# Reordering the attention front of a cross-attention and mixture-of-experts kernel

## What was changed

On TensorE the first batch's transposes move ahead of both transposed key projections, the second batch's transposes and projection move to the two sides of the first similarity, and the fourth batch's similarity moves behind the first hidden transposes. Idle products are placed at two more points (one and two of them) and write bank 7 instead of bank 5 in the early part. ScalarE's copies follow the new order. VectorE normalises batch 1 before it takes the statistics of batch 2, and takes the first similarity's statistics before the x statistics of batch 3. GpSimd takes the root for similarity 0 ahead of that for the fourth batch of x.

```diff
--- before.py
+++ after.py
@@ -285,13 +285,14 @@
                 if k + 1 < 2 * NF:
                     low_d(k + 1)
 
-            for b in range(B):
+            for b in range(3):
                 root(0, b)
+            root(1, 0)
+            root(0, 3)
             pool.wait_ge(gwhi_ready, 1)
             nc.gpsimd.tensor_tensor(gw_parts[:, :, E:2 * E], gw[:], gw_parts[:, :, 0:E].bitcast(F32), ALU.subtract)\
               .then_inc(gwlo_ready, 1)
             low_gu(0)
-            root(1, 0)
             root(1, 1)
             pool.wait_ge(scaled_ready, 1)
             nc.gpsimd.tensor_tensor(x1[:, 3, :], prob[:, 3, :], xs[:, 3, :], ALU.add).then_inc(x1_ready[1], 1)
@@ -383,18 +384,18 @@
             table_change = {6: lambda: (softmax_exp(2), softmax_exp(3)), 15: lambda: logit_exp(1)}
 
             kv_copy(0)
+            ln_copy(0)
             kvT_copy(0)
-            kvT_copy(1)
-            ln_copy(0)
+            q_copy(0)
+            ln_copy(1)
             act.wait_ge(vec_in, 16)
             nc.scalar.activation(gates[:], vec[:, V_GATES:V_GATES + 2], ACT.Tanh).then_inc(gates_ready, 1)
             nc.scalar.activation(gamma_scaled[:], gamma, ACT.Copy, scale=SIM_SCALE).then_inc(gamma_ready, 1)
-            q_copy(0)
+            kvT_copy(1)
             act.wait_ge(gw_in, 16)
             nc.scalar.copy(gw_parts[:, :, 0:E], gw[:]).then_inc(gwhi_ready, 1)
+            q_copy(1)
             high_gu(0)
-            ln_copy(1)
-            q_copy(1)
             act.wait_ge(shift_ready, 1)
             for t in range(HALF, NT):
                 nc.scalar.activation(ln[:, t, :], xs[:, t, :], ACT.Identity, scale=rstd[:, 0, t:t + 1],
@@ -630,17 +631,16 @@
             x_stats(0)
             normalise(0, 0, 1, xs, ln, ln_ready)
             x_stats(1)
+            normalise(0, 1, 2, xs, ln, ln_ready)
             x_stats(2)
-            normalise(0, 1, 2, xs, ln, ln_ready)
+            sim_stats(0)
             x_stats(3)
             dve.wait_ge(gamma_ready, 1)
-            sim_stats(0)
-            dve.wait_ge(rstd_ready, 4)
-
+            sim_centre(0)
+            dve.wait_ge(rstd_ready, 5)
             nc.vector.scalar_tensor_tensor(shift[:], meanvar[:, 0, HALF:NT, 0], -1.0, rstd[:, 0, HALF:NT],
                                            ALU.mult, ALU.mult).then_inc(shift_ready, 1)
-            sim_centre(0)
-            sim_logits(0, 5)
+            sim_logits(0, 4)
             sim_stats(1)
             sim_centre(1)
             sim_logits(1, 6)
@@ -829,24 +829,26 @@
                 if k >= 2:
                     down(k - 2)
 
-            def keep_warm(n):
+            def keep_warm(n, idle_ps):
 
                 for i in range(n):
-                    last = nc.tensor.matmul(bank[5][:, :], zeros[:, 0:P], zeros[:], start=True, stop=True)
+                    last = nc.tensor.matmul(idle_ps[:, :], zeros[:, 0:P], zeros[:], start=True, stop=True)
                 last.then_inc(warm_done, 1)
 
             pe.wait_ge(zeros_ready, 1)
-            keep_warm(10)
+            keep_warm(10, bank[7])
             pe.wait_ge(ctxw_in, 16)
             project(0)
-            project_transposed(0)
-            project_transposed(1)
             pe.wait_ge(ident_ready, 2)
             transposes(0, lnT_ps, ln, ln_ready, lnT_done)
+            project_transposed(0)
+            keep_warm(1, bank[7])
             query(0)
+            transposes(1, lnT_ps, ln, ln_ready, lnT_done)
             similarity(0)
-            transposes(1, lnT_ps, ln, ln_ready, lnT_done)
+            project_transposed(1)
             query(1)
+            keep_warm(2, bank[7])
             similarity(1)
             pe.wait_ge(kv_ready, 1)
             project(1)
@@ -856,10 +858,10 @@
                 transposes(b, lnT_ps, ln, ln_ready, lnT_done)
             for b in (2, 3):
                 query(b)
-            for b in (2, 3):
-                similarity(b)
-            keep_warm(2)
+            similarity(2)
+            keep_warm(2, bank[5])
             hidden(0)
+            similarity(3)
             hidden(1)
             first_gate(0)
             route(0)
```

## The computation

```python
kv = k_v @ W_k.T + b_k                       # 4 batches of 256 rows, 64 wide
q = einsum('bij,bjd->bid', layernorm(x), kv) # x: 4 x 256 x 256
sim = einsum('bid,bjd->bij', q, kv) * 256 ** -0.5
sim = (sim - mean(sim)) * rsqrt(var(sim) + 1e-6) * ln_gamma + ln_beta
x = x + tanh(g_xattn) * softmax(sim)
h = layernorm(x)
routed = 4 of 16 experts per token, out of 2 of 4 groups, each swiglu 256 -> 128 -> 256
x = x + tanh(g_ffn) * (routed + shared_swiglu(h))
```

## The kernel as it stood

| | |
|---|---|
| median of 3 runs | 189.58 us (189.53 to 194.33) |
| the profiled execution, time | 189.92 us |
| its span | 188.1 us |
| PE busy | 178.7 us, 95% |
| DVE busy | 128.7 us, 68% |
| POOL busy | 122.6 us, 65% |
| ACT busy | 99.3 us, 53% |
| granted TensorE clock, mean | 0.998 |
| chain that ended last, by engine | PE 75%, DVE 9%, ACT 4%, DMA 4%, issue 3%, POOL 3% |

### One profiled run, no edit

The page is one execution under the profiler, slowest core; times in us unless marked ns, Lnnn a source line. Parts: engine busy times, 40 slices in busy tenths (PEclk is TensorE's granted clock), DMA queues, the critical chain, the costliest instruction groups (busy, mean ns, idle before and its releaser), DMA issues.

```text
span 188.1 us, 3252 instructions
## 1 busy us (share of the span) xinstructions
PE 178.7 (95%) x990; PEld 150.1 (80%) x990; DVE 128.7 (68%) x295; ACT 99.3 (53%) x197; POOL 122.6 (65%) x245
## 2 busy tenths in 40 slices
PE   6879699999999899999999999999999999999993
PEld 5645457888888788898888888888888888888892
DVE  2588988998695699975469958655545465655453
ACT  2348826714559754665485645555445545555320
POOL 2263163966893899997547876677777766677410
PEclk9999999999999999999999999999999999999999
DMA  5957400005856257521121003221222212111603
GB/s 160 305 204 189 157 3 0 2 0 165 248 180 162 109 165 235 173 70 51 45 55 34 0 10 113 56 56 59 64 78 69 70 60 56 56 56 56 169 1 112
DMA packets 10349, 18.13 MB, mean 96 GB/s; under 512 B 1821, under 2 KB 3869, under 8 KB 10334
## 3 DMA queue, kind: packets, MB, share of 16 engines
q1 hardware_dynamic: 9408, 16.98, 29.7%
q10 hardware_dynamic: 926, 0.96, 1.9%
HBM read 16.82 MB, written 1.11 MB: 95 GB/s over the span
## 4 chain that ended last, share of the span: by engine, by line
PE 75%; DVE 9%; ACT 4%; DMA 4%; issue 3%; POOL 3%; SPq 0%; DVEq 0%; ACTq 0%; POOLq 0%
PE bank L773 47%; PE bank L819 24%; DMA xs<-x_in 4%; POOL rstd L263 2%; DVE logit L481 2%; DVE stats L444 1%; DVE weighted L531 1%; PE bank L745 1%; POOL w_lo L271 1%; PE bank L786 1%; ACT silu_g L370 1%; PE bank L705 1%; DVE act_lo L519 1%; ACT L370 1%; ACT L348 1%
## 5 line engine op out<-in xcount | busy, mean ns | idle before, releaser
L271 POOL TENSOR_TENSOR w_lo<-w_raw,w_hi 128x128 fp32r<-128x128 f32 x144 | 79.4, 580 | 32.6 <-ACT w_hi L319 32.5
L773 PE MATMUL bank<-hT_hi,w_hi 128*128 128x512 f32 x142 | 56.6, 398 | 0.0
L773 PE MATMUL bank<-hT_lo,w_hi 128*128 128x512 f32 x142 | 56.0, 394 | 0.0
L531 DVE TENSOR_TENSOR weighted<-silu_g,w_row 128x512 f32<-128x512 f32 x30 | 24.4, 814 | 39.8 <-ACT silu_g L370 39.7
L773 PE MATMUL bank<-hT_hi,w_lo 128*128 128x512 f32 x142 | 44.7, 396 | 0.0
L279 POOL TENSOR_TENSOR wd_lo<-w_raw,wd_hi 128x128 fp32r<-128x128 f32 x72 | 34.3, 495 | 7.5 <-ACT wd_hi L325 6.6
L379 ACT CAST act_hi<-act_f 128x512 fp32r<-128x512 f32 (+1 forms) x37 | 22.5, 610 | 30.3 <-DVE act_f L539 21.9
L370 ACT ACTIVATE silu_g<-bank 128x512 f32<-128x512 f32 x36 | 21.4, 595 | 19.7 <-PE bank L773 19.6
L773 PEld LDWEIGHTS bank<-hT_hi,w_lo 128*128 128x128 f32 x142 | 26.7, 188 | 6.3
L773 PEld LDWEIGHTS bank<-hT_hi,w_hi 128*128 128x128 f32 x142 | 26.8, 189 | 5.1
L319 ACT CAST w_hi<-w_raw 128x512 fp32r<-128x512 f32 x36 | 22.2, 617 | 16.4 <-PE bank L773 16.3
(11 more groups left out here) (101 smaller groups left out, 142.2 us busy)
## 6 DMA issues: line engine op xcount, KB each, us to landing
w_row<-weight_rows SPq DMA_DIRECT2D x31, 256.0 KB, 3.3
w_raw<-w_in SPq DMA_DIRECT2D x18, 384.0 KB, 3.9
xs<-x_in SPq DMA_DIRECT2D x3, 256.0 KB, 7.2
out<-x SPq DMA_DIRECT2D x6, 128.0 KB, 2.8
cw<-ctxw_in ACTq DMA_DIRECT2D x1, 276.2 KB
vec<-vecs_in ACTq DMA_DIRECT2D x1, 265.0 KB, 6.8
out<-x ACTq DMA_DIRECT2D x2, 128.0 KB, 1.8
xs<-x_in SPq DMA_DIRECT2D x1, 128.0 KB, 2.6
```

The lines of the kernel that those rows point to most:

```text
L271: nc.gpsimd.tensor_tensor(w_lo[:, k % 2, cols], w_raw[:, n, cols], w_hi[:, k % 2, cols].bitcast(F32), ALU.subtract).then_inc(lo_gu, 1)
L531: nc.vector.tensor_tensor(weighted[:, par, :], silu_g[:, par, :], w_row[:, par, :], ALU.mult)\
L773: last = nc.tensor.matmul(dst, w[:, par, w0 + c * P:w0 + (c + 1) * P], m, start=i == 0, stop=i == len(parts) - 1, skip_group_check=True)
```

## A guess before measuring

The end of the second hidden transposes was taken to set the time: 0.45 us gained, mostly spent by the similarity, 26.95 against 26.94 us. If 0.8 us arrived, some 0.4 us would stay; forecast 189.4 us, range 188.8 to 190.1.

## Measured

The kernel now needs 1.1% more time.

Over 26 runs of each kernel the changed one took a median of 192.78 us (190.11 to 198.38), the one before 190.35 us (189.44 to 198.81). The medians lie 2.4 us apart. The ratio, taken without the outlying executions, is 1.0114, 95% interval 1.0081 to 1.0146: slower by about 1.1%. The profiled execution of the changed kernel took 190.23 us (span 188.4), against 189.92 us (span 188.1) before. So the profile shows 0.3 us of the 2.4 us.

The account below looks back on a forecast made before the run.

Parts of the forecast that it names:

- The granted clock was already full, so they return nothing.: Three extra idle products on TensorE: they fit into waits for copies and gain 0 us, the clock being full.
- The front's sum: Work before the hidden transposes: query 1.0 us earlier, first logits 0.8 us, about 0.45 us reaching the hidden states.
- the 0.45 us that the forecast sent on to the hidden states: ScalarE's copies behind the last normalising: second exponentials start near 19.85 us rather than 20.30, and this gain reaches the hidden states.
- the similarity between the two hidden transposes: Fourth similarity on TensorE: 0.95 us between the hidden transposes, second ending near 26.95 us, front's gain mostly spent.
- From about 30 us the matmul stream is not touched: TensorE's matmuls from about 30 us: almost without a gap, unchanged, so only the second hidden transposes' end counts.
- The strongest way to a slower end: Front gains nothing through a late copy or root, similarity still adds about 0.55 us: 190.1 us; no chance of its own.

Follow-up runs that it names:

- the repeat: The changed kernel measured once more with no edit: six executions, 189.19 us at a mean clock of 1.00 and 192.30 to 193.04 us at 0.982 or 0.973.

## Looking back

### Why the prediction was wrong

**The main cause.** The changed kernel is slower because in most executions TensorE's granted clock falls from 2.4 to 1.2 GHz near 25 us and stays there until about 32 us. In the profile of such an execution the stretch from the first hidden transposes to the route's transposes took 7.71 us instead of 5.10 us, and the whole 192.44 us instead of 190.23 us. In a variant with the fourth similarity put back ahead of the hidden transposes, where one chip gave both kinds, executions with such a fall took 191.78 us and those without 188.80 us (medians). The fall comes from TensorE being left idle ahead of it. The change pulled its early work about 2.1 us forward while the chain of VectorE and ScalarE behind came only 0.7 us forward (0.54 us of this lies in how the two profiles open; between two profiles that open alike the second similarity moved from 14.85 to 13.46 us and the first hidden transposes from 25.28 to 25.31), and it moved a similarity out of the hole: busy TensorE time from 15 to 24 us went from 7.56 to 6.02 us, with waits of 0.62, 0.23, 1.91 and 0.78 us. Counted over all executions:

| kernel | PE busy 15 to 24 us | mean clock 0.970 to 0.982 and the time up | mean clock 0.945 to 0.965 |
|---|---|---|---|
| before (two chips) | 7.56 us | 0 of 46 | 17 of 46 |
| changed (first measurement) | 6.02 us | 20 of 28 | 0 of 28 |
| changed (again) | 5.85 us | 5 of 6 | 0 of 6 |
| changed, similarity put back | 6.24 us | 7 of 12 | 0 of 12 |
| changed, waits filled from 20 us on | 7.82 us | 2 of 12 | 0 of 12 |
| changed, similarity back, waits filled | 8.29 us | 0 of 12 | 0 of 12 |
| before, early waits filled | 7.17 us | 1 of 12 | 0 of 12 |
| before, similarity moved alone | | 2 of 6 | 3 of 6 |

The kernel before also had seven executions at 0.989 to 0.991 and one at 0.561 (297.56 us) among the 46; one execution of the changed kernel (194.29 us) and one with the waits filled from 20 us on (194.00 us) had 0.989, and none of these stands in a column. The busy times are each from one profile, that of the similarity put back from one that fell near 24 us; 7.56 us with 0 of 46 and 7.82 us with 2 of 12 show that their sum alone does not order the kernels. Two pairs of kernels differ in nothing but products of zeros placed in the later waits, and both keep the new order of the front: with the similarity put back the falls went from 7 of 12 to none of 12, and with it left where the change put it from 5 of 6 to 2 of 12. So it is the idleness, not the order. Which of the waits decides stays open, as no run filled one alone.

**"The granted clock was already full, so they return nothing."** This was said of the three added idle products, and it is the step that failed. The prediction took the clock as full and fixed and gave it no term in its sum, neither for the idle products nor for the waits that the change opens. What the runs showed in its place is a fall in 20 of 28 executions that costs between 2.2 and 3.3 us. The clock of 1.00 was one execution's, the profiled one. The kernel before had falls in 17 of 46 later executions, from its early waits for copies (0.68 and 0.46 us, twice each), and the first three times already held one of 194.33 us, where the times of such executions lie (193.8 to 196.7 us). Idle products in those waits took such falls from 9 of 23 to none of 12, and the median from 194.29 to 190.01 us on that chip. So idle products can be worth far more than the wait that they sit in, and a wait that is added can cost more than it lasts. On the Trainium skill's page "TensorE: Matmul & The Clock Gate" (Part 1: The HAM clock gate) the gate judges recent activity in a window that runs freely and does not restart with the kernel, so the same program can switch at other moments. The traces agree: the same changed kernel had 1.00 in one profiled execution and 0.982 in another.

**What the change removed.** The change also took away the early falls, 17 of 46 before and none of 34. How it nets out depends on how often each occurs: on the chip of the first measurement 16 of the 26 times of before were at 190.9 us or below, and the median went up 2.4 us; on the chips of the experiments the kernel before had medians of 193.84 and 194.29 us, and the changed kernel, on the first of them, 192.67 us. The verdict of 1.1% is that of the first measurement, and its ratio leaves the early falls out. Without any fall the change gained nothing either: 190.1 to 190.2 us in three executions, where the sixteen of before up to 190.9 us had a median of 189.7 us; on the chip of the repeat one execution of 189.19 us stands against 188.8 to 189.8 us.

**The front's sum** met the profile at full clock, but in part by luck. Forecast and measured: first similarity 9.95 and 9.56 us, first logits 14.3 and 13.91, second exponentials 19.85 and 19.58, end of the second hidden transposes 26.95 and 26.88. The measured front had a head start of 0.54 us, since the opening idle products took 4.06 us there and 4.64 us in the profile before. Over the five profiles with the new order of the front the first logits started at 13.91 to 14.65 us and the second exponentials at 19.58 to 20.32 us, so both forecasts lie inside a scatter as wide as the gain. With the fourth similarity put back and the waits filled, the profile opened as that of the kernel before did (first key projection at 5.89 us): the first logits came at 14.65 us (15.09 before, so 0.44 us gained and not 0.8), the second exponentials at 20.32 us (20.30 before) and the first hidden transposes at 25.31 us (25.28 before). There the 0.45 us that the forecast sent on to the hidden states did not arrive. By the rows, what spent it is a term that the sum lacks: the logits now run beside GpSimd's subtraction of low parts and took 1.35 us, not 0.88, so that the operation behind them started at 16.03 us, against 16.01 before. No run took that contention away. At the end of the front two sizes also cancelled in the first profile: the first hidden transposes made way for the similarity at 25.16 us, not 25.35, and the similarity took 1.06 us, not 0.95. And the sum itself ended at 26.95 us against 26.94, no gain at all; the 0.2 us by which 189.4 us lies under 189.58 us has no term.

That the similarity between the two hidden transposes (1.06 us) would spend what the front gains held: with it put back alone, and at the same mean clock of 0.982, the median fell from 192.44 to 191.78 us.

**"From about 30 us the matmul stream is not touched"** was nearly right. The profiled execution lost 0.3 us there: a row of weights came back from memory 0.35 us later (VectorE waited 1.18 us for it, not 0.75), and TensorE waited 0.5 us once more. No run took this apart, and it may be a transfer's scatter: with the similarity put back VectorE's wait was 0.66 us, and in the kernel before with its early waits filled 1.02 us.

**"The strongest way to a slower end"** was sought in a front that gains nothing because a copy or a root comes late, at 190.1 us. In the two profiles of the new order that open at 5.89 us the front did gain nothing, though by their rows for the contention above, and that is worth half a microsecond at most. The rival that was missing is the clock, at 192.8 us.

### What to carry to other kernels

Before moving TensorE's work forward in a front that other engines pace, ask what is left where it stood: a hole of idle waits can drop the granted clock for microseconds, in some executions and not in others. Read the mean granted clock of every execution, not of the profiled one, and judge by counts. Filling waits of half a microsecond to two with products of zeros into a free bank removed the early falls (9 of 23 to none of 12) and, with the similarity put back, the later ones (7 of 12 to none of 12), at ratios to the kernel before of 0.9991 and 0.9998. And the same opening instructions took from 3.97 to 4.64 us in eight profiles: a gain of half a microsecond in a front is not read from one pair of profiles.

### What the runs showed of the hardware

The clock can fall with no single long wait ahead of it: in the profile of the changed kernel that fell, the waits behind 15 us were 1.00, 0.23, 1.92 and 0.78 us, with transposes and small products between. In the profile of the old order with the moved similarity the timeline shows a single wait of 0.68 us, behind projections and transposes, ahead of a fall near 9.3 us. Once fallen, it stayed at 1.2 GHz for 6.8 us in the first, although TensorE had hardly a wait, and until 29.8 us in the second, some 20 us.

Two scalar_tensor_tensor operations of VectorE (128x256) took 1.35 us instead of 0.88 while GpSimd subtracted the low parts of weights, and GpSimd's four operations 2.06 instead of 1.69 us. This is the timeline of POOL after, beside the operation of VectorE at 13.91 above:

```profile
13.93 2.06 POOL L271 TENSOR_TENSOR w_lo<-w_raw,w_hi 128x128 fp32r<-128x128 f32 x4
```

All five profiles of kernels with the new order of the front show the 1.35 us; the three of the old order, where the two do not run side by side, show 0.88 us. It took back 0.47 us of the 1.18 us by which the first logits started earlier in the profile at full clock. The centring, which reads a PSUM bank and one large operand in SBUF, took 0.86 us beside the same subtraction in the kernel before, and 0.87 us ahead of it in the changed one. The Trainium skill's page "GPSIMD Engine Reference" (1. Specifications) has the two engines share their SBUF interfaces, with contention when VectorE reads two SBUF inputs; the trace agrees with that, though no run separated the two.
